# Weighted sums of attention in four quarters over four slots, in place of both halves in one slot

**Profile.** One profiled execution on the slowest core, in us unless ns is written; L12 is line 12 of the kernel. 1 busy time (PEld: TensorE's weight loads), 2 busy tenths in 40 slices (PEclk: granted clock), 3 DMA queues, 4 the chain that ended last, 5 costly groups with the idle time before them and its releaser, 6 DMA issues.

```text
span 1376.4 us, 18866 instructions; the slowest of 8 cores (1356.3 to 1376.4 us)
## 1 busy us (share of the span) xinstructions
PE 1116.6 (81%) x5565; PEld 530.0 (39%) x5672; DVE 752.7 (55%) x1653; ACT 554.8 (40%) x1014; POOL 159.1 (12%) x265
## 2 busy tenths in 40 slices
PE   0877887666699798898898888989987478599997
PEld 0433434333244344343444443434443233244443
DVE  2555427555467778487687686786865701112121
ACT  1433323444356555465574655556744600000000
POOL 2000000111200110100101001000011021111111
PEclk9989988988899999899999999999998889799999
DMA  9932112778965644746665656553549499965653
GB/s 198 244 113 85 39 47 93 229 236 254 170 106 131 121 108 116 128 97 139 101 122 117 124 127 130 113 124 97 121 94 170 80 251 205 241 198 140 156 147 105
DMA packets 217347, 193.32 MB, mean 140 GB/s; under 512 B 151320, under 2 KB 180120, under 8 KB 213152
## 3 DMA queue, kind: packets, MB, share of 16 engines
q1 hardware_dynamic: 172608, 122.86, 38.6%
q0 software_dynamic: 44640, 69.26, 22.2%
HBM read 129.12 MB, written 48.27 MB: 129 GB/s over the span
## 4 chain that ended last, share of the span: by engine, by line
PE 50%; DMA 18%; DVE 13%; issue 11%; ACT 6%; SPq 0%; DVEq 0%; POOL 0%; ACTq 0%; POOLq 0%
PE ps_j L595 7%; PE ps_s L725 6%; PE ps_j L701 5%; PE ps_t L595 5%; PE ps_t L701 5%; PE ps_s L595 4%; ACT es L1067 4%; PE ps_s L686 3%; DMA ptb<-es 3%; PE ps_s L687 3%; PE ps_j L725 3%; DMA OUTT<-yb 3%; PE ps_t L725 3%; DMA wf<-WF 3%; DVE nmx L923 3%
## 5 line engine op out<-in xcount | busy, mean ns | idle before, releaser
L923 DVE TENSOR_REDUCE nmx<-ps_s 128x1 f32<-128x128 f32 (+15 forms) x128 | 165.1, 1290 | 146.0 <-PE ps_s L689 145.8
L1067 ACT ACTIVATE es<-ps_s,nmx 128x128 bf16<-128x128 f32 (+15 forms) x128 | 148.8, 1162 | 146.3 <-DVE nmx L923 111.5
L1055 ACT ACTIVATE eg<-kpb,nmg,qp 128x128 bf16<-128x128 bf16 (+14 forms) x120 | 149.0, 1242 | 104.3 <-DVE es L943 103.5
L686 PE MATMUL ps_s<-kT,qT 128*128 128x512 bf16 (+3 forms) x314 | 110.6, 352 | 41.5 <-ACT es L1067 39.8
L725 PE MATMUL ps_s<-aoT,wo 128*128 128x512 bf16 x503 | 117.7, 389 | 24.0 <-DVE yb L952 21.4
L595 PE MATMUL ps_j<-xnT,wq 128*128 128x512 bf16 x470 | 109.2, 385 | 7.9 <-DMA wq<-WQ 7.4
L595 PE MATMUL ps_j<-xnT,qf 128*128 128x512 bf16 x452 | 111.7, 401 | 0.9 <-issue 0.4
L687 PE MATMUL ps_s<-kT,qT 128*128 128x512 bf16 (+3 forms) x315 | 107.1, 352 | 2.7 <-ACT es L1067 2.5
L595 PE MATMUL ps_t<-xnT,wq 128*128 128x512 bf16 x468 | 107.4, 379 | 0.6
L952 DVE TENSOR_TENSOR yb<-ps_s,yb 128x512 f32<-128x512 f32 x32 | 20.3, 686 | 148.0 <-PE ps_s L725 74.7
L943 DVE TENSOR_TENSOR es<-es,eg 128x128 bf16<-128x128 bf16 (+15 forms) x128 | 92.9, 726 | 14.4 <-DVE es L941 1.4
(11 more groups left out here) (129 smaller groups left out, 1629.7 us busy)
## 6 DMA issues: line engine op xcount, KB each, us to landing
xt<-X SPq DMA_DIRECT2D x16, 1024.0 KB, 9.5
wf<-WF SPq DMA_DIRECT2D x16, 1024.0 KB, 8.7
xy<-XT SPq DMA_DIRECT2D x64, 256.0 KB, 4.3
y_dram<-xy POOLq DMA_DIRECT2D x64, 256.0 KB, 3.3
yb<-y_dram SPq DMA_DIRECT2D x64, 256.0 KB, 5.7
OUTT<-yb POOLq DMA_DIRECT2D x64, 256.0 KB, 4.9
wq<-WQ POOLq DMA_DIRECT2D x32, 256.0 KB, 8.3
ao_dram<-ao POOLq DMA_DIRECT2D x64, 128.0 KB, 2.9
```

The source lines that it names most:

```text
L686: pe.matmul(o, q0, kT[:, k0:k0 + w], start=True, stop=False)
L923: ve.reduce_max(nmx[s % 2][:], ps_s[:, b0:b0 + (s % NT + 1) * 128], AX.X, negate=True).then_inc(v_mx, 1)
L1055: ac.activation(e[:, 0:kl - 128], kpb[h % 2][:, 0:kl - 128], AF.Exp, bias=nmg[:, s:s + 1], scale=qp[:, s:s + 1], accum_out=sm[:, 2:3])
L1067: ac.activation(es[s % 3][:, 0:kl], ps_s[:, b0:b0 + kl], AF.Exp, bias=nmx[s % 2][:], accum_out=sm[:, 0:1]).then_inc(a_es, 1)
```

**Timings so far.**

| what | value |
|---|---|
| time, median of 3 runs | 1381.61 us (1379.95 to 1407.55) |
| profiled execution, its own time | 1377.89 us |
| span of its slowest core (6) | 1376.4 us |
| PE (TensorE) busy | 1116.6 us, 81% |
| DVE (VectorE) busy | 752.7 us, 55% |
| ACT (ScalarE) busy | 554.8 us, 40% |
| chain that ended last | PE 50%, DMA 18%, DVE 13%, issue 11%, ACT 6% |

**Computes.**

```python
xn = _layernorm(x, axis=-1)                    # x: (8, 2048, 2048)
# attention: H = 8 heads of DH = 256, KVH = 2 key/value heads
q, k, v = xn @ Wq, xn @ Wk, xn @ Wv            # split into heads; rope on q and k
scores = jnp.einsum('bhtd,bhsd->bhts', q, k) * scale
scores = jnp.where(causal, scores, NEG)
out = jax.nn.softmax(scores, axis=-1) @ v
geo = qp[..., :, None] * kp[..., None, :]      # outer product of two projections
geo_out = jax.nn.softmax(jnp.where(causal, geo, NEG), axis=-1) @ v
out = out + scales * (geo_out - out)           # then @ Wo
# feed-forward: ternary weights of {-1, 0, 1}
x = x + out @ Wo + einsum('bsi,oi->bso', xn, q_weight) + bias
```

**Change tried.** The two halves of a group's weighted sums are each cut in two parts at the middle of the key chunks. Part 0 of half 0 runs in slot j = 2, part 1 in j = 3, and those of half 1 in j = 0 and j = 1 of the next group. A part's place is behind the slot's scores and ahead of its Q or F job. A half takes its bank in its first part and is counted as done in its second; the copies, the stores of ao and the places in the list of jobs move to the slot of the second part. The last group of all is done whole in one slot as before.

```diff
+def weigh_parts(s):
+    m, q = (s - 6) // 4, (s - 6) % 4
+    if s < 6 or m >= NU // 4:
+        return []
+    if m == NU // 4 - 1:
+        return [(m, half, part) for half in range(2) for part in range(2)] if q == 0 else []
+    return [(m, q // 2, q % 2)]
+
+def weighed(s):
+    return [(m // 4, m % 4, half) for m, half, part in weigh_parts(s) if part == 1]
+
 for _s in range(NSLOT):
-    if _s >= 6 and (_s - 6) % 4 == 0 and _s - 3 < NU:
-        _h, _, _g, _ = unit(_s - 3)
-        _job(("OV", _h, _g, 0), "a")
-        _job(("OV", _h, _g, 1), "a")
+    for _h, _g, _half in weighed(_s):
+        _job(("OV", _h, _g, _half), "a")
...
-            def weigh(h, g, half):
+            def weigh(h, g, half, part):
                 n = JOB[("OV", h, g, half)]
                 p = pt if g % 2 else ptb
-                for k in range(4):
-                    pe.wait_ge(d_pt[k], 16 * (4 * h + g + 1))
-                o = open_job(n)
+                if part == 0:
+                    for k in range(4):
+                        pe.wait_ge(d_pt[k], 16 * (4 * h + g + 1))
+                    open_job(n)
+                o = jbank(BANK[n])
                 last = 4 * g + 3
-                for kc in range(last + 1):
+                mid = 2 * g + 2
+                for kc in range(0, mid) if part == 0 else range(mid, last + 1):
...
-                m.then_inc(p_job, 1)
+                if part == 1:
+                    m.then_inc(p_job, 1)
...
-                if s >= 6 and (s - 6) % 4 == 0 and s - 3 < NU:
-                    h, _, g, _ = unit(s - 3)
-                    weigh(h, g, 0)
-                    weigh(h, g, 1)
+                for m, half, part in weigh_parts(s):
+                    weigh(m // 4, m % 4, half, part)
...
-                if s >= 6 and (s - 6) % 4 == 0 and s - 3 < NU:
-                    oh, _, og, _ = unit(s - 3)
-                    out_copy(oh, og, 0)
-                    out_copy(oh, og, 1)
+                for oh, og, half in weighed(s):
+                    out_copy(oh, og, half)
```

More of the change, by code:

```diff
@@ L523, in _ @@
                     store_y(F_NO[main_job(s - 1)])
-                if s >= 6 and (s - 6) % 4 == 0 and s - 3 < NU:
-                    h, _, g, _ = unit(s - 3)
[L526 to L529, removed]
+                for h, g, half in weighed(s):
+                    copied(gp, JOB[("OV", h, g, half)])
+                    gp.dma_start(out=ao_dram[2 * h + half][:, g * 512:(g + 1) * 512],
+                                 in_=ao[half][:]).then_inc(d_ao[half], 16)
                 if s < NU and s % NT == 2:
```

**Outcome.** Change in run time: -4.4%.

The changed kernel took 1323.41 us (median of 4 runs, 1319.26 to 1326.82) against 1380.81 us for the kernel before: 57 us less. The ratio on record is 0.956, with a 95% interval of 0.9522 to 0.9598; the two medians alone give 0.958. In some executions of any of these kernels the cores of one die show a lower granted clock and take some per cent longer; ratios leave such executions out.

A forecast was written before the change was run, and what follows sets the result against it. TensorE was taken to bound the attention stage. Gains of 10 us (transposes), 8 (es), 6 (pace) and one or two in the last head made 25 us of 1381.6: 1356 us predicted, range 1335 to 1380.

The forecast's parts named there:

- waits for transposes: TensorE's waits for transposed weights before the weighted sums, outside the last head: 10 us won of some 14 us.
- pace behind the waits: Matmuls run slower for a while after a wait for transposes; fewer waits give back 6 us.
- waits for es: TensorE's short waits for ScalarE to have read the score banks, partly filled by moved matmuls: 8 of 40 us won.
- TensorE bounds the stage: Attention stage, 400 to 1100 us: TensorE works almost always, except 39.8 us for es and some 36 us for transposes.
- Two quarters of the group before cover the wait: In attention, two quarters run ahead of the wait for transposes; next scores and VectorE's later transposes come earlier.
- In the last rows of a head VectorE is nearly full: Last rows of each head: VectorE is nearly full itself, listed under what is not won; no separate size.
- The last group is not split: End of the attention stage: the last group stays whole, so its 13.9 us wait stays.
- One or two microseconds in the last head: Last head of attention: one or two microseconds more won; two more of its waits have too little work to fill them.
- The way to slower: Second half's bank waits for ScalarE's copy, weight buffer frees three slots later: 0.7 us in 31 groups, without gain 1403 us.

**Why the prediction was wrong: right direction, half the size.**

The main cause of the 57 us: TensorE no longer stands still before the weighted sums until the transposed weights have landed, and no longer runs at the lower clock behind those waits. Over heads 1 to 6 (of 0 to 7) on core 6, 554.45 to 505.17 us and so 49.3 us less, the waits for transposes fell from 27.8 to 0.8 us, or from 31.7 with one of 3.9 us that the profile puts down to another cause. TensorE's busy time for the same work fell from 494.7 to 479.5 us, at a granted clock of 1.00 in place of 0.97. Together that is 46 of 49 us.

The waits went in two ways. Group 3's weights (buffer pt) are asked for in group 0 of the next head: there TensorE comes later, 9.2 to 11.2 us after the head's first row maximum in place of 6.8. Group 0's weights (buffer ptb) are asked for in group 1: there the weights come earlier, the last transpose issued at 18.7 to 21.1 us in place of 21.4 to 23.6, since no 8 us block stands ahead of the scores that they are made from. That quarters are not needed was shown: with both halves uncut in one slot and only one slot later the kernel took 1322.97 us, 0.9545 of before, against 0.956 for the change.

The whole ledger of the six heads, predicted and measured:

| what | predicted | measured |
|---|---|---|
| waits for transposes | 10 us | 27.0, with the one of 3.9: 30.9 us |
| pace behind the waits | 6 us | 15.3 us |
| waits for es: for ScalarE to have read the score banks | 8 us (whole stage) | 10.2 us |
| new waits for the rotated queries, issue | 0 | -5.6, -1.5 us |
| sum | 24 us | 49.3 us |

- "TensorE bounds the stage, and waits for transposes and for es": right. Both waits shrank, and the stage with them. VectorE's and ScalarE's busy times did not move (752.7 to 750.5 and 554.8 to 554.5 us).
- "Of the waits for transposes outside the last head, some 14 us, 10 are won": this is the step that failed. The waits from 400 to 1100 us sum to 38.9 us, of which 11.1 lie in the last head: 27.8 us are outside it. The prediction doesn't show how it came to 14, but 27.8 less 13.9 gives it, and 13.9 us is the wait at the end of the stage. Its matmul begins at 1109.81 us, outside that stretch, so it was subtracted from a sum that did not hold it. Of the 17 us by which the term missed, this is the greater part; the rest is that nearly all of the waits were won, where 10 of 14 had been taken.
- "For the pace after waits 6": mis-sized, 15.3 us measured. The prediction's own example pointed higher: 15 matmuls took 4.83 us where 16 took 3.62, so about 1.4 us in that one job alone; the slow stretch covered other matmuls too, and nine of eleven waits had one. That the pace hangs on the standing still was shown by the kernel before with the idle time filled with 10 useless matmuls: six heads became 2.4 to 14.1 us shorter (14.1 on core 6), the real work took 8 to 19 us less, and the kernel 0.9909 of before.
- "Of the waits for es 8": right in size, 25.2 to 15.0 us. It is not all profit: 5.6 us of new waits for the rotated queries (qT) appeared. The kernel with the uncut sums one slot later kept 21.6 us of waits for es and was as fast. With the uncut block, groups 0 to 3 of a head took 16.4, 18.5, 22.8 and 27.0 us, in quarters 16.0, 20.2, 21.8 and 25.7 (medians of six heads): what the quarters fill in the long groups they take as work in group 1.
- "Two quarters of the group before cover the wait, and VectorE's later transposes come earlier": right, and these are two mechanisms for two waits. With quarters for the sums of groups 0 to 2 alone the waits for pt went (0.7 us left) and 18.4 us for ptb stayed; with quarters for group 3 alone the ptb waits went and 17.7 us for pt stayed.
- "In the last rows of a head VectorE is nearly full, so little is won there": too cautious; those four slots went from 28.0 to 25.7 us.
- "The last group is not split, so its 13.9 us wait stays": it fell to 10.4 us. "One or two microseconds in the last head": 5.8 us on core 6.
- The way to slower, a second half that waits for the first one's copy and a buffer that comes free three slots later: the queue did form. Transposes waited 13.9 us for the sums in the six heads, where before they had no such wait, and ScalarE's waits for transposes (es buffers) rose from 18.3 to 22.2 us. But none of it is among TensorE's waits; those put down to issue in the sums are 1.7 us in all.

What is left open: how much of the first head's 10.0 us on core 6 belongs to the change. It started 7.4 us later after than before; the first heads of the other cores took 85.7 to 90.0 us before and 82.2 to 87.0 us after.

**What to carry to other kernels.**

When an engine that bounds a stage consumes what a long chain makes (here scores, softmax, mix, transposing DMA), place the consumer by when the chain delivers, and try moving it one step later before cutting it up: the move alone gave all of it here. Look also at what the consumer stands ahead of: a long block ahead of the scores delays the very weights that the next sums wait for. Price an idle gap of TensorE as the wait and the slow matmuls behind it. Before subtracting a wait from a total, look whether the total's stretch holds it.

**What the runs showed of the hardware.**

150 useless matmuls ahead of the waits made the kernel 0.9% faster. Waits for transposes of 2.4 to 3.9 us lowered TensorE's granted clock in nine of eleven places (1.00 to 0.85 over the 11.2 us behind one of 2.36 us; still 1.00 behind one of 2.38 us), while six heads of the kernel with the sums one slot later, with some 30 waits, none over 1.7 us and 29.5 us in all, ran at 1.00.
